# Copying the first transposed image before the rope tables and the gate tanh on ScalarE

### What is the reference?

```python
x = x + jnp.tanh(g_xattn[0]) * _L0_xattn_ref(ctx_4096, ctx_4096, _layernorm(x, axis=-1))
x = x + jnp.tanh(g_ffn[0]) * _L0_ffn_ref(_layernorm(x, axis=-1), ...)
x = x + jnp.tanh(g_xattn[1]) * _L1_xattn_ref(_layernorm(x, axis=-1), ctx_4096, ctx_4096, itok_BxS2_0_2047, ...)
x = x + jnp.tanh(g_ffn[1]) * _L1_ffn_ref(_layernorm(x, axis=-1), ...)
...
# _L0_xattn_ref: attention without heads
sim = jnp.einsum('ncs,nds->ncd', key, query) * KC ** (-0.5)
sim = jax.nn.softmax(sim, axis=1)
context = jnp.einsum('ncd,nds->ncs', sim, value)
...
# _L1_xattn_ref: 32 query heads, 8 key heads of 16 features, with rope
cos, sin = _rope_cos_sin(position_ids)
q = q * cos + _rotate_half(q) * sin
k = k * cos + _rotate_half(k) * sin
```

### What does the change do?

On ScalarE the copy of the first transposed image, `xt0_copy(0)`, stands right behind `normalize(0, 0)`, before `rope_trig()` and `gates_tanh()`; it stood behind both. The lists of the other engines are the same.

```diff
             normalize(0, 0)
+            xt0_copy(0)
             rope_trig()
             gates_tanh()
-            xt0_copy(0)
             normalize(0, 1)
             value_heads(0)
             exp0(0)
```

### What does the profiler show before the change?

The page is one execution under the profiler, slowest core; times in us unless marked ns, Lnnn a source line. Parts: engine busy times, 40 slices in busy tenths (PEclk is TensorE's granted clock), DMA queues, the critical chain, the costliest instruction groups (busy, mean ns, idle before and its releaser), DMA issues.

```text
span 239.1 us, 5118 instructions
## 1 busy us (share of the span) xinstructions
PE 228.2 (95%) x1662; PEld 167.5 (70%) x1662; DVE 192.3 (80%) x518; ACT 141.3 (59%) x313; POOL 132.7 (55%) x213
## 2 busy tenths in 40 slices
PE   7999999899999989999999999899999998899994
PEld 7975788688878867576776576566766566478883
DVE  6489977857498997996799998999989798865851
ACT  2878988854633548426967545793776446456420
POOL 5236899989988781605622927379143205376600
PEclk9999999999999999999999999999999999999999
DMA  6999991310000000000000000000010100001112
GB/s 214 395 429 395 378 402 50 110 65 3 0 1 3 0 0 4 0 3 0 4 1 0 3 0 3 1 3 1 0 47 0 44 3 1 16 32 44 44 47 88
DMA packets 6649, 16.93 MB, mean 71 GB/s; under 512 B 992, under 2 KB 992, under 8 KB 5856
## 3 DMA queue, kind: packets, MB, share of 16 engines
q1 hardware_dynamic: 6336, 16.60, 18.2%
q10 hardware_dynamic: 288, 0.01, 0.1%
HBM read 14.51 MB, written 2.10 MB: 69 GB/s over the span
## 4 chain that ended last, share of the span: by engine, by line
PE 79%; DVE 14%; issue 4%; ACT 1%; POOL 0%; ACTq 0%; DVEq 0%; POOLq 0%
PE bank L1550 40%; PE bank L1541 8%; PE bank L1660 6%; PE bank L1611 5%; PE bank L1691 5%; DVE QM L1202 3%; PE bank L1604 3%; PE bank L1598 3%; PE bank L1705 3%; PE bank L1678 3%; PE bank L1559 2%; DVE NMHL L1182 2%; DVE X L1132 1%; PE bank L1566 1%; PE bank L1683 1%
## 5 line engine op out<-in xcount | busy, mean ns | idle before, releaser
L1182 DVE TENSOR_REDUCE NMHL<-bank 128x4 f32<-128x512 f32 x64 | 40.1, 677 | 2.5 <-PE bank L1660 2.4
L714 ACT ACTIVATE PT<-bank 128x512 f32<-128x512 f32 x64 | 34.2, 602 | 5.9 <-PE bank L1683 5.9
L625 ACT ACTIVATE XN<-X,shift,rstd 128x512 f32<-128x512 f32 x32 | 26.0, 817 | 11.5 <-POOL shift L412 11.3
L1132 DVE SCALAR_TENSOR_TENSOR X<-bank,small,X 128x512 f32<-128x512 f32 x24 | 17.8, 744 | 13.5 <-PE bank L1550 13.1
L1550 PE MATMUL bank<-wo_s,HT 128*128 128x512 f32 x96 | 24.4, 403 | 1.0 <-issue 1.0
L1550 PE MATMUL bank<-wq_s,HT 128*128 128x512 f32 x96 | 25.0, 409 | 0.0
L1550 PE MATMUL bank<-w_s,H 128*128 128x512 f32 x96 | 24.2, 401 | 0.0
L1111 DVE BATCH_NORM_STATS2 stats<-X 128x6 f32<-128x512 f32 x32 | 21.9, 686 | 2.4 <-DMA X<-in_x 2.0
L423 POOL TENSOR_TENSOR X<-X,gbias 128x512 f32<-128x512 f32 x16 | 21.0, 1314 | 4.9 <-ACT XN L625 4.7
L372 POOL TENSOR_TENSOR HT<-UT,HT 128x512 fp32r<-128x512 f32 x8 | 10.3, 1285 | 20.6 <-ACT HT L561 20.6
L1550 PEld LDWEIGHTS bank<-wo_s,HT 128*128 128x128 f32 x96 | 17.4, 188 | 5.6 <-issue 1.5
(11 more groups left out here) (150 smaller groups left out, 505.8 us busy)
## 6 DMA issues: line engine op xcount, KB each, us to landing
X<-in_x SPq DMA_DIRECT2D x8, 256.0 KB, 10.8
ct<-in_ctx_t SPq DMA_DIRECT2D x8, 256.0 KB, 6.6
C<-in_ctx SPq DMA_DIRECT2D x8, 256.0 KB, 6.8
out<-X SPq DMA_DIRECT2D x8, 256.0 KB, 2.0
PT<-in_lora_a SPq DMA_DIRECT2D x1, 1024.0 KB, 8.0
w_raw<-in_w SPq DMA_DIRECT2D x1, 1024.0 KB, 10.0
PT<-in_lora_b SPq DMA_DIRECT2D x1, 1024.0 KB, 12.1
wq_raw<-in_wq SPq DMA_DIRECT2D x1, 1024.0 KB, 14.8
```

What stands on the lines that cost most here:

```text
L625: act.activation(XN[:, n % XNBUF], X[:, s], ACT.Identity, bias=shift[:, layer, s], scale=rstd[:, layer, s]).then_inc(xn_ready[layer], 1)
L714: act.activation(PT[:, 2 * (n % TILES) + n // TILES], bank_of(f"S2_{s}_{n}")[:], ACT.Exp).then_inc(on["exp1_done"], 1)
L1132: dve.scalar_tensor_tensor(out=X[:, s], in0=y, scalar=scale, in1=X[:, s], op0=ALU.mult, op1=ALU.add).then_inc(resid_done[layer], 1)
L1182: dve.tensor_reduce(NMHL[:, s % 2, gp, :, 0, 2 * m:2 * m + 2].rearrange("p g r -> p r g"), bank_of(f"S1_{s}_{n}")[:].rearrange("p (r g t) ...
```

### How fast was the old version?

| | before |
|---|---|
| median of 3 runs | 240.94 us (240.85 to 241.85) |
| the profiled execution: own time / span | 240.85 us / 239.1 us |
| TensorE matmul busy | 228.2 us, 95% |
| VectorE busy | 192.3 us, 80% |
| ScalarE busy | 141.3 us, 59% |
| GpSimd busy | 132.7 us, 55% |
| granted TensorE clock, mean | 0.999 |
| chain that ended last | PE 79%, DVE 14%, issue 4%, ACT 1% |

### What was expected?

TensorE, busy 95% of the span, bounds the kernel; the first context product comes 1.7 us later behind ScalarE's late exponential, all carried to the end: 240.94 + 1.7 = 242.6 us, range 241.8 to 243.3 us.

### What happened to the run time?

Slower: a run takes 0.64% more time than it did.

The changed kernel takes 242.56 us (median, 241.76 to 243.97) against 241.10 us before (240.56 to 241.85). The ratio is 1.0064, with a 95% interval of 1.0042 to 1.0086. The difference of the medians is 1.46 us.

The account below looks back on a forecast made before the run.

Parts of the forecast that it names:

- TensorE bounds the start, and the product waits for ScalarE: Start to about 15.7 us: chain unbroken on TensorE through the first context product, which depends on ScalarE's first probabilities.
- The earlier copy gains nothing: ScalarE's copy ends at about 10.1 us instead of 10.7, but its TensorE reader still starts at 11.1 us.
- The block of 3.17 us moves as a whole and the normalize is 2.1 us late: ScalarE's loads, sine, cosine and tanh begin at about 10.1 us, end near 13.3; second normalize starts there, 2.1 us later.
- The rest of the shift is absorbed by the old wait for the maximum: First exponential at about 14.2 us instead of 12.51; the 0.4 us it waited for the maximum absorb the rest.
- 13.3, 0.72 and 0.26: ScalarE: second normalize at 13.3 us, value copy 0.72 us behind, taking 0.26 us; first exponential at about 14.2 us.
- All of the delay reaches the end: First context product 1.7 us later, no transfer behind it to take up the delay: 240.94 + 1.7 = 242.6 us.
- The sine's table load could slip ahead of the copy's wait: ScalarE rival: load falls into idle time, second normalize under 1 us late, 241.0 us; within 0.5% had chance 0.13.

Follow-up runs that it names:

- the second trace: The changed kernel run once more with no edit, to read its trace at a full TensorE clock; 242.23 us, ratio 1.0064 to the kernel before.

### Why was the prediction right?

**The main cause.** The copy has to wait for TensorE's transposes, and in the new order the rope tables, the tanh and their two table loads wait with it. They used to fill that time. Measured from the transposes, the first exponential starts 5.28 us behind them instead of 3.58 (1.70 us later), and the first context product 6.36 us instead of 4.76 (1.60 us later). With the old order kept and four spare copies put right ahead of that exponential, which made it late by the same 1.70 us, the kernel took 242.35 us against 240.81, and the changed kernel on the same chip took 242.23.

**TensorE bounds the start, and the product waits for ScalarE: right.** The chain of the old kernel ran over TensorE from 1.51 us up to this product, and on to 17.45 us; the forecast let it end at about 15.7, which changes nothing. In the changed one it runs from the transposes over the copy, both loads, the second normalize and the exponential to the same product.

**The earlier copy gains nothing: right.** The score product that reads it starts 2.16 us behind the start of the transposes in the changed kernel (9.54 to 11.70) and 2.17 us before (8.93 to 11.10). It stands behind the second keys-and-values product either way. This is its row in the old kernel:

```profile
11.10 1.05 PE L1598 MATMUL bank<-ct,xt 128*128 128x128 f32 x8
```

**The block of 3.17 us moves as a whole and the normalize is 2.1 us late: right.** It measured 3.17 us again, and the second normalize started 2.17 us later against the transposes. The Trainium skill, "ScalarE: Activation LUTs", section "What ACT_TABLE_LOAD costs", gives about 1283 ns for the load and about 1380 ns of drain with every switch of the set. The traces agree with the first, at 1.28 us each. They show no drain beside it, and here the measurement decides: the load at 10.79 us starts 0.02 us after the copy (10.17 to 10.77), and the sine starts 0.01 us after the load. Two switches cost 2.6 us here.

**The rest of the shift is absorbed by the old wait for the maximum: right.** Before, the exponential had waited 0.36 us for the maximum of the scores. The second normalize is 2.17 us late and the exponential 1.70, so 0.47 us were absorbed. The other 0.11 us of them is a step that the forecast sized too large: it let the exponential follow the whole value copy of 0.26 us, and in the trace it starts 0.15 us behind that copy's start (14.67 to 14.82). Its own terms (13.3, 0.72 and 0.26) add up to 14.3 us, 1.8 us late, and it wrote 14.2; that its 1.7 us met the exponential's 1.70 is in part the luck of this rounding. With the copy put between the rope tables and the tanh, the normalize was 0.41 us late and the exponential not at all, and the kernel took 241.11 us against 240.81, a ratio of 0.9997 (0.9979 to 1.0016).

**All of the delay reaches the end: right within the scatter.** The forecast carried 1.7 us. The product was 1.60 us late and the medians differ by 1.46 us (242.56 against 241.10). The other small term that was too large is the step from the exponential to the product: it took 1.18 us before and 1.08 us after, as the scaling of the probabilities on VectorE fell from 0.43 to 0.34 us. The row of before:

```profile
13.20 0.43 DVE L1144 TENSOR_SCALAR PR<-PR,smx,small 128x128 f32<-128x128 f32 x1
```

The other 0.14 us lies within the interval of the ratio. The traces show directly that nothing behind the product gives the delay back. From its start to the end of the span they have 225.4 us in the old kernel (13.69 to 239.1), 225.5 with the copy between the rope tables and the tanh, 225.3 with the tanh behind the second normalize and 225.4 with the spare copies. The changed kernel has 224.7 us at a full clock, and 227.1 in the trace in which the lower clock cost 1.7. The 0.7 us between 225.4 and 224.7 go with one instruction of VectorE at 46 to 49 us, told below. What else differs from trace to trace is the start: the transposes begin at 8.71 to 9.83 us, and TensorE's work up to them reads nothing that these edits move.

**The sine's table load could slip ahead of the copy's wait: it did not.** In the changed kernel the load starts at 10.79 us, behind the copy.

**What the forecast left out.** The rope tables are late too, and with them VectorE's products of keys, the maximum behind them and GpSimd's sum of the rotated keys. TensorE waited 0.35 us for those keys, and 0.39 us for the second normalize. But both lie beside the path to the exponential: with the tanh moved behind the second normalize, TensorE's wait for that normalize went away, the wait for the probabilities grew from 0.37 to 0.94 us, and the kernel stayed at 242.32 us. The forecast also had no place for the clock, which is told below.

### What carries over to other kernels?

Work of an in-order engine that waits for nobody, here two table loads with three small functions, is best put into the time in which the engine would wait anyway; a step with a wait that is moved ahead of it makes all of it late. To see whether a moved step brings anything, look at what its reader waits for: here the reader of the copy started at 11.10 us in the old order, 0.42 us after the copy had ended, because it stood behind another product. To price a delay, follow it to the first product of the bounding engine that needs it, and take off the waits that it had on the way.

### What did the runs show of the hardware?

**TensorE's clock.** These are stretches of the changed kernel's first trace. Behind the stretch and its length stand the busy times of TensorE's products, its weight loads, VectorE, ScalarE and GpSimd, then the granted clock as a share of 2.4 GHz, the share of the DMA engines and GB/s.

```profile
13.00:16.00 3.00, 1.89 (x14) 1.38 (x13) 1.74 (x8) 2.99 (x9) 1.19 (x4) 0.97 1.06 442
16.00:18.00 2.00, 2.00 (x4) 0.97 (x5) 1.00 (x5) 1.54 (x6) 1.01 (x3) 0.50 1.01 426
18.00:20.00 2.00, 2.00 (x11) 1.95 (x11) 1.11 (x3) 0.91 (x2) 0.00 (x0) 0.69 1.02 430
```

In the stretch from 13 to 16 us TensorE was busy for 1.89 of 3.00 us, with no single wait over 0.39 us, and then the clock was 0.50, the level of 1.2 GHz, until some point between 18 and 20 us. The context product took 2.08 us there and the scores 1.77, against 1.12 and 1.05 us at 2.4 GHz in the second trace, so that 1.7 us went with it (0.96 and 0.72). The Trainium skill, "TensorE: Matmul & The Clock Gate", section "What's actually happening", says that a gate passes part of the clock's pulses according to how busy the engine has lately been; that it falls here behind a stretch with idle time agrees. The same waits did not always bring it: 4 of 22 executions of the changed kernel had a mean clock of 0.993, and none of 20 of the kernel before. But two kernels made for tests, in which TensorE also waited, for 1.3 us in all (the changed kernel with the tanh behind the second normalize) and for 1.46 us at once (the old order with the spare copies), had no such execution in 9. It is not shown that the waits are its cause: these counts are too small for it, and filling the waits was not tried.

**VectorE behind GpSimd.** In the trace of the old kernel, the scaling of the probabilities of one later image took 1.33 us, though its form took 0.35 us elsewhere. One row of GpSimd's timeline and one of VectorE's, from the trace of before:

```profile
44.90 2.50 POOL L372 TENSOR_TENSOR wq_s<-wq_raw,wq_s 128x512 fp32r<-128x512 f32 x2
46.15 1.33 DVE L1144 TENSOR_SCALAR PR<-PR,smx,small 128x128 f32<-128x128 f32 x1
```

And in the second trace of the changed kernel:

```profile
47.49 2.58 POOL L372 TENSOR_TENSOR wq_s<-wq_raw,wq_s 128x512 fp32r<-128x512 f32 x2
48.59 0.35 DVE L1144 TENSOR_SCALAR PR<-PR,smx,small 128x128 f32<-128x128 f32 x1
```

In the first case VectorE's instruction came 1.25 us behind the start of GpSimd's pair, just as its second instruction began by half of 2.50, and ended 0.08 us after that one. In the second case it came 1.10 us behind and kept its usual length, as if it had got in between the two. The order of the steps does not decide this: in the other four traces (the changed kernel's first, and those of the three kernels with an edit for a test) the offset was 1.20 to 1.26 us and the instruction took 1.33 to 1.39. The Trainium skill, "SBUF — State Buffer", section "SBUF: two separate sides", says that the two engines share one pair of ports as an exclusive lock: a GpSimd instruction, or a VectorE instruction that needs the pair (in a mode with two ports, or with two inputs in SBUF), holds it from its start for the whole instruction, and the other is blocked. The lengths in all six traces fit this, though no run shows whether this instruction needs the pair. In the five traces with the long form TensorE's next context product waits 0.7 us, and in the one with the short form it does not. Against the trace of before, TensorE's products ran 2.43 us late ahead of this place (46.73 against 44.30) and 1.73 us behind it (55.23 against 53.50). So an offset of some 0.1 us between two engines goes with 1.0 us of one instruction and 0.7 us of the kernel. That is a reading of the traces and was not tried by itself. It is one candidate for the scatter of each kernel's times; the other is the start, where the first transposes lie up to 1.1 us apart. The kernel before alone scatters over 1.3 us in one set of executions and 1.95 us in the other, about as much as the effect of the change.
